# A conditional four-layer kernel: rotation tables in the expert loop, angles spread ahead of it, and tile-wise sums shared with GpSimd

## The chip, the cores and the metric

One core of one Trainium2 chip. The metric is device time in microseconds (us). The engines are TensorE (PE; its weight loads are listed as PEld), VectorE (DVE), ScalarE (ACT), GpSimd (POOL) and SyncE (SP, here only a DMA queue). Names such as DVEq are an engine's sequencer.

## The reference

x has 32 sequences (B) of 32 tokens (S) with 128 features (D), f32. Four layers run one after another; each sequence selects its own weights:

```python
# L0: adapter. hidden = gelu(x @ down_W.T + down_b); expert of the sequence (16 experts, 32x32);
#     + domain_emb; @ up_W.T + up_b; + residual; layer norm with gamma, beta
# L1: expert of the sequence (8 experts), 128 -> 512 -> 128, each with own biases, gamma, beta
h = gelu(x @ Wi[e] + bi[e]);  r = h @ Wo[e] + bo[e] + x;  x = layernorm(r) * gamma[e] + beta[e]
# L2: condition c of the sequence in (0, 1, 2) selects one of three branches
nr  = gelu(x @ w1_nr) @ w2_nr;   tsr = gelu(x @ w1_tsr) @ w2_tsr
sr  = gelu(gelu(x @ w1_sr) @ w2_sr) @ w3_sr          # biases left out here
x = layernorm(x + (nr, tsr, sr)[c]) * gamma + beta
# L3: rotation by two angles of the sequence; x0..x3 are features 4q..4q+3
out = [x0*ct + x1*st, -x0*st + x1*ct, x2*cp + x3*sp, -x2*sp + x3*cp]
```

## The kernel before

The 1024 tokens are eight tiles (t = 0 to 7) of 128 tokens. Every engine has its own instruction stream, written out by hand, with semaphores between them; each engine executes its stream strictly in order.

Layer 0 works on groups of tiles `GROUPS_0 = ((0,2,4,6), (5,7), (1,3))`: products into PSUM, squares and row sums (ScalarE, or `bn_stats` on VectorE for tiles 5 and 7), the inverse root as a power on GpSimd (L1178, L1180), scaling to z0 (L712 on ScalarE, L937 on VectorE), transposing on TensorE (L548), and gamma and beta with the copy to `x1T` (L726 ScalarE, L943 VectorE). `keep_warm(n)` (L449) issues n products that nobody reads; `L0_WAITS = (1, 0, 5)` of them follow the three groups of transposes.

Layer 1 sorts the sequences by expert on chip (a rank, a permutation `perm`, window starts) and then runs NW = 14 windows of four sequences with one expert each. For window w GpSimd gathers four 32-column blocks (`gather`, L1183, L1192) into `xs`; TensorE runs `up(w)` (L553, product L561), then `down(w-1)` (L566: transpose of the residual L571 and products L574), then `backT(w-3)` (L578, L582). ScalarE makes the GELU (L736). VectorE's loop (L997) has in iteration w: `norm_stats(w-1)` (L960, L961), `scatter(w-3)` (L975, gamma, beta and the write to the sorted-back place), the register loads of two windows when w is odd (L1003), `residual(w+1)` (L955), and `normalize(w-1)` (L968), which waits for the power that GpSimd makes of the variance (L1206, L1207). `down(w+1)` waits for normalize(w-1), whose input lay in the same bank. Each engine also has small tasks between windows.

The angles: theta and phi of each sequence become eight sines in sorted order (`sines_r`, L718). `spread` (L1199, GpSimd) and `spread_o` (L994, VectorE) arrange them by tile, and in window 1 TensorE sends them and the branch masks to all token partitions by three products (L592, L595, L598) in bank 1. ScalarE copies them to `holds` and `trig` (L743, L744).

Layer 2 runs on two halves of 512 columns, the second in two quarters: first layers (L611), second layer (L616, L617), masks with `holds` (`mask_2` and `mask_1` on VectorE, `mask` L1226 on GpSimd), then `last_layer(g)` (L619, L626 to L632) for groups of tiles `GROUPS_2 = ((0,1), (2,3), (4,5), (6,), (7,))`, token-major in PSUM. The tail of each tile: ScalarE squares with row sum (L774), GpSimd power (L1170), VectorE `l2_gamma` (L1034: u = psum * gamma), `l2_beta` (L1041: z = u * rstd + beta). Then the rotation: ScalarE makes y_a = z * cosine in two half products (`l2_cosines`, L783), VectorE y_b = swapped z * sine in two half products (`l2_sines`, L1052; GpSimd L1238 for tile 0; for tile 7 VectorE also makes y_a, L1055), and a sum y = y_a + y_b (L1069; GpSimd L1256 for tiles 4 and 5). Stores: SP queue for tiles 0, 2, 3 and three of four rows of 7; ScalarE queue for tile 4 and one row of 7; GpSimd's indirect DMA (`scatter_tile`, L1244) for tiles 1, 5, 6.

Of the kernel before, what the change touches and what calls it, by code (L numbers as in the profile page):

```python
# [33 lines left out]
P = 128  # L34
# [18 lines left out]
L0_WAITS = (1, 0, 5)  # L53
# [17 lines left out]
GROUPS_2 = ((0, 1), (2, 3), (4, 5), (6,), (7,))  # L71
LAST_BANK = (7, 0, 6, 2, 3)
POOL_SINES = 0
POOL_SUM = 2
# [7 lines left out]
QUARTER_OF = (0, 0, 1, 2, 2)  # L82
SP_ROWS = {0: range(BT), 2: range(BT), 3: range(BT), 7: range(BT - 1)}
ACT_ROWS = {4: range(BT), 7: range(BT - 1, BT)}
Y_COUNT = {0: 1, 1: 2, 2: 3, 3: 4, 6: 5, 7: 6}


def conditional_layers(nc, x, idx_domain, idx_expert, idx_cond, theta, phi,
# [5 lines left out]
    with ctx:  # L94
# [3 lines left out]
        def sem(name):  # L98
# [87 lines left out]
        trig = sb("trig", [P, 8, NT])  # L186
        holds = sb("holds", [P, 3, B])
# [31 lines left out]
        u2 = sb("u2", [P, NT, D])  # L219
        z2 = sb("z2", [P, NT, D])  # L220
        y_a = sb("y_a", [P, NT, D])
        y_b = sb("y_b", [P, NT, D])
# [20 lines left out]
        hold_r_ready, rank_order_psum, holds_ready, sines_r_ready = (  # L243
            sem("hold_r_ready"), sem("rank_order_psum"), sem("holds_ready"), sem("sines_r_ready"))
# [17 lines left out]
        z0T_psum, x1_ready = sem("z0T_psum"), sem("x1_ready")  # L262
# [20 lines left out]
        block = ctx.enter_context(nc.Block())  # L283

# [95 lines left out]
        def _(sp):  # L380
# [64 lines left out]
        def _(pe):  # L445
# [139 lines left out]
            for w in range(NW):  # L585
                e_next = window_expert(ENG.PE, w)
                up(w)
                if w == 1:
                    pe.wait_ge(ld_vec2, 16 * 7)
                    T.transpose(bank[1][:, 0:NR - R_NR], vec_rows2[:, :], ident[0:NR - R_NR, 0:NR - R_NR])  # L590
                    pe.wait_ge(hold_r_ready, 1)
                    T.matmul(bank[1][:, P:P + 3 * B], ones[:, :], hold_r.rearrange("b c r -> b (c r)"),  # L592
                             start=True, stop=True)
                    pe.wait_ge(spread_ready, 1)
                    T.matmul(bank[1][:, 2 * P:2 * P + 8 * NT], to_rows.rearrange("b r s -> b (r s)"),  # L595
                             spread.rearrange("b k t -> b (k t)"), start=True, stop=True)
                    pe.wait_ge(spread_o_ready, 1)
                    T.matmul(bank[1][:, 3 * P:3 * P + NT], to_rows.rearrange("b r s -> b (r s)"),  # L598
                             spread_o[:, :], start=True, stop=True).then_inc(rank_order_psum, 1)
# [19 lines left out]
            def last_layer(g):  # L619
# [3 lines left out]
                pe.wait_ge(w_last_ready, 1)  # L623
                for t in GROUPS_2[g]:
# [39 lines left out]
        def _(act):  # L664
# [35 lines left out]
            V.activation(sines[:, 4:8:2], ang[:, 2:4], ACT.Sin)  # L700
            V.activation(sines[:, 5:8:2], ang[:, 2:4], ACT.Sin, scale=-1.0).then_inc(sines_ready, 1)
# [28 lines left out]
            for w in range(NW):  # L730
# [3 lines left out]
                for c in range(NC1):  # L734
# [3 lines left out]
                    if c % 2:  # L738
                        last.then_inc(gelu_done, 1)
                if w == 1:  # L740
                    act.wait_ge(rank_order_psum, 1)
                    V.copy(vecT[:, R_NR:], bank[1][:, 0:NR - R_NR]).then_inc(small_ready, 1)
                    V.copy(holds.rearrange("p c r -> p (c r)"), bank[1][:, P:P + 3 * B]).then_inc(holds_ready, 1)  # L743
                    V.copy(trig.rearrange("p k t -> p (k t)"), bank[1][:, 2 * P:2 * P + 8 * NT]).then_inc(trig_ready, 1)  # L744
# [33 lines left out]
            def l2_cosines(g):  # L778

                for t in GROUPS_2[g]:  # L780
                    act.wait_ge(z2_ready, t + 1)
                    for a in range(2):
                        last = V.activation(pairs(y_a, t)[:, :, a, :], pairs(z2, t)[:, :, a, :], ACT.Copy,  # L783
                                            scale=trig[:, 2 * a, t:t + 1])
                    last.then_inc(ya_ready, 1)

# [5 lines left out]
            l2_cosines(0)  # L792
# [3 lines left out]
            l2_cosines(1)  # L796
            for g in (2, 3, 4):
                l2_squares(g)
            l2_cosines(2)
            l2_cosines(3)  # L800
# [488 lines left out]
```

## Time and profile before

| what | value |
|---|---|
| runs | 76.25, 76.4, 77.38 us; median 76.4 |
| profiled execution, its own time | 76.25 us |
| its span, first to last instruction | 74.5 us |
| TensorE granted clock, mean over the span | 0.968 of full |
| busy PE / DVE / ACT / POOL | 66.0 / 48.8 / 46.3 / 45.3 us |

The profile is one execution. Its span is 1.75 us shorter than the execution's own time. A busy share is an average: an engine with free time may still be late at one point, so the timelines and the chain of waits (the work that ended last, followed back through what released it) are read beside it. All times in rows are us from the span's start, durations in the grouped view in ns.

### The profile page before, as it was taken

What the parts mean: (1) busy time and instruction counts of PE and PEld (TensorE: products, weight loads), DVE (VectorE), ACT (ScalarE), POOL (GpSimd) and SP (SyncE); (2) the same over time, 40 slices, a digit from 0 to 9 for tenths busy, and PEclk for the clock granted to TensorE, in tenths of its full rate; (3) what the DMA queues carried; (4) which work ended last, traced back from release to release, by engine and by line L of the source; (5) the groups of instructions that cost most, each with busy time, mean ns of one, the idle gap of its engine ahead of it and who ended that gap; (6) DMA issues with size and microseconds to landing.
All of it is one profiled execution on the core that took longest, in us unless ns stands there. A gap on an engine that the chain in (4) does not pass through costs nothing.

```text
span 74.5 us, 2092 instructions
## 1 busy us (share of the span) xinstructions
PE 66.0 (89%) x482; PEld 57.6 (77%) x482; DVE 48.8 (66%) x177; ACT 46.3 (62%) x154; POOL 45.3 (61%) x146
## 2 busy tenths in 40 slices
PE   4999999999999999999999999999999999992000
PEld 4976596978889999999999999975447999991000
DVE  4998978572740456777777777766753096988920
ACT  0253699848799455666677766633737498697400
POOL 5994677165175277678888694442490085778870
PEclk9999999999999999999999999999999999999755
DMA  0690399997864366173435440000000000011132
GB/s 1 155 213 16 106 304 294 286 257 176 267 193 136 83 232 176 40 200 109 124 120 153 128 154 9 0 0 0 0 0 0 9 0 0 9 49 40 35 79 71
DMA packets 7924, 7.86 MB, mean 106 GB/s; under 512 B 1991, under 2 KB 5033, under 8 KB 7913
## 3 DMA queue, kind: packets, MB, share of 16 engines
q1 hardware_dynamic: 7156, 7.38, 35.2%
q10 hardware_dynamic: 660, 0.16, 1.3%
q0 software_dynamic: 96, 0.20, 0.9%
q8 instruction: 4, 0.07, 0.4%
q14 instruction: 8, 0.06, 0.3%
HBM read 7.21 MB, written 0.52 MB: 104 GB/s over the span
## 4 chain that ended last, share of the span: by engine, by line
PE 75%; DVE 8%; ACT 5%; issue 3%; POOL 3%; DVEq 2%; POOLq 0%
PE bank L561 17%; PE bank L574 17%; PE bank L611 8%; PE bank L453 5%; PE bank L497 3%; PE bank L502 2%; PE bank L466 2%; PE bank L571 2%; PE bank L582 2%; DVE y_b L1052 2%; DVE z L1041 2%; PE bank L616 2%; PE bank L617 2%; ACT y_a L783 1%; PE bank L534 1%
## 5 line engine op out<-in xcount | busy, mean ns | idle before, releaser
L736 ACT ACTIVATE hT<-bank,vecT 128x128 f32<-128x128 f32 x56 | 16.2, 368 | 8.5 <-PE bank L561 8.4
L561 PE MATMUL bank<-xs,wi_st 128*128 128x128 f32 x112 | 14.7, 276 | 0.2 <-POOL xs L1192 0.2
L574 PE MATMUL bank<-wo,hT 128*128 x112 | 14.8, 275 | 0.0
L561 PEld LDWEIGHTS bank<-xs,wi_st 128*128 128x128 f32 x112 | 13.5, 192 | 0.3 <-issue 0.3
L574 PEld LDWEIGHTS bank<-wo,hT 128*128 128x128 f32 x112 | 13.7, 192 | 0.0
L1192 POOL COPY xs<-x1T 128x32 f32 x54 | 8.9, 209 | 3.4 <-ACT x1T L726 2.4
L769 ACT ACTIVATE h<-bank,vecT 128x512 f32<-128x512 f32 (+1 forms) x13 | 7.5, 589 | 4.5 <-PE bank L611 3.2
L1207 POOL TENSOR_TENSOR rstd<-vpe,mhalf 128x1 f32<-128x1 f32 x14 | 8.1, 575 | 1.2
L453 PE MATMUL bank<-busy 128*128 128x128 f32 x44 | 7.7, 334 | 1.1 <-DVE busy L828 1.1
L1206 POOL TENSOR_SCALAR vpe<-mv 128x1 f32<-128x1 f32 x14 | 3.2, 226 | 8.9 <-DVE mv L961 8.9
L968 DVE TENSOR_SCALAR z<-bank,mv,rstd 128x128 f32<-128x128 f32 x14 | 5.7, 410 | 4.1 <-POOL rstd L1207 1.9
L453 PEld LDWEIGHTS bank<-busy 128*128 128x128 f32 x44 | 7.0, 243 | 1.2 <-DVE busy L828 1.1
L611 PE MATMUL bank<-x2T,w 128*128 128x512 f32 (+1 forms) x20 | 7.8, 507 | 0.0
L975 DVE TENSOR_SCALAR x2T<-bank,vecT 128x128 f32 x14 | 5.7, 410 | 2.4 <-PE bank L582 0.8
L1170 POOL TENSOR_TENSOR rstd<-sumsq,mhalf 128x2 f32<-128x2 f32 (+1 forms) x5 | 3.2, 644 | 5.2 <-ACT squares L774 5.2
L960 DVE BATCH_NORM_STATS2 st<-bank 128x6 f32<-128x128 f32 x14 | 4.1, 296 | 2.9 <-PE bank L574 2.8
L955 DVE TENSOR_SCALAR xrT<-xs,vecT 128x128 f32<-128x128 f32 x14 | 4.0, 287 | 1.9 <-issue 1.3
L611 PEld LDWEIGHTS bank<-x2T,w 128*128 128x128 f32 x20 | 3.6, 190 | 1.9 <-issue 1.7
L1226 POOL TENSOR_TENSOR h<-h,holds 128x512 f32<-128x512 f32 (+1 forms) x4 | 3.9, 995 | 1.5 <-ACT h L769 1.2
L783 ACT ACTIVATE y_a<-z,trig 128x64 f32<-128x64 f32 x14 | 3.9, 344 | 1.0 <-DVE z L1041 1.0
L1034 DVE TENSOR_TENSOR u<-bank,g2r 128x128 f32<-128x128 f32 x8 | 2.0, 286 | 3.8 <-ACT squares L774 3.0
L774 ACT ACTIVATE squares<-bank,root_eps 128x128 f32<-128x128 f32 x8 | 2.8, 357 | 1.7 <-PE bank L632 1.7
(192 smaller groups left out, 138.4 us busy)
## 6 DMA issues: line engine op xcount, KB each, us to landing
wi_st<-in_L_cond_Wi SPq DMA_DIRECT2D x14, 256.0 KB, 2.9
x_tok<-in_x SPq DMA_DIRECT2D x2, 256.0 KB, 3.9
out_x<-y SPq DMA_DIRECT2D x15, 16.0 KB, 1.4
w<-in_L_cond_w_sr SPq DMA_DIRECT2D x1, 128.0 KB, 3.6
w2s<-in_L_cond_w_sr SPq DMA_DIRECT2D x1, 128.0 KB, 3.0
out_x<-y ACTq DMA_DIRECT2D x5, 16.0 KB, 1.7
ew<-in_L_cond_expert_W ACTq DMA_DIRECT2D x1, 64.0 KB, 3.1
up_rows<-in_L_cond_up_W SPq DMA_DIRECT2D x1, 64.0 KB, 3.9
```

What stands on the lines that cost most here:

```text
L453: T.matmul(bank[b][:, 0:P], busy[:, :], busy[:, :], start=True, stop=True)
L561: last = T.matmul(up_chunk(w, c), wi_st[:, w % 3, c * P:(c + 1) * P], xs[:, w % NXS, :], start=True, stop=True)
L574: last = T.matmul(o, hT[:, w % 2, c * P:(c + 1) * P], wo[:, bass.ds(e, 1), c, :], start=False, stop=(c == NC1 - 1))
L611: T.matmul(bank[L2_BANK[h, k]][:, cols[0]:cols[1]], w1[:, k, :], x2T[:, h * HC + cols[0]:h * HC + cols[1]], start=True, stop=True).then_in ...
L736: last = V.activation(hT[:, w % 2, c * P:(c + 1) * P], up_chunk(w, c), ACT.Gelu, bias=vecT[:, bass.ds(e * NC1 + (R_BI + c), 1)])
L769: V.activation(dst, bank[L2_BANK[h, k]][:, cols], ACT.Gelu, bias=vecT[:, r:r + 1]).then_inc(l2_gelu, 1)
L783: last = V.activation(pairs(y_a, t)[:, :, a, :], pairs(z2, t)[:, :, a, :], ACT.Copy, scale=trig[:, 2 * a, t:t + 1])
L960: then(V.bn_stats(st1[:, w % 2, :], bank[6 + w % 2][:, 0:D]))
L968: V.tensor_scalar(z1[:, w % LAG, :], bank[6 + w % 2][:, 0:D], mv1[:, w % 2, 0:1], rstd1[:, w % 2, 0:1], ALU.subtract, ALU.mult).then_inc(z ...
L975: V.tensor_scalar(x2T[:, bass.ds(c, P)], bank[w % 2][:, 0:P], vecT[:, bass.ds(e + R_G1, 1)], vecT[:, bass.ds(e + R_BE1, 1)], ALU.mult, ALU ...
L1192: last = V.tensor_copy(xs[:, w % NXS, j * S:(j + 1) * S], x1T[:, bass.ds(c, S)])
L1207: V.tensor_tensor(rstd1[:, w % 2, :], vpe1[:, w % 2, :], mhalf[:, 0:1], ALU.pow).then_inc(rstd1_ready, 1)
```

## The change

1. The spreading. The three spreading products move from window 1 to a place behind the last z0 transposes, into bank 7, and wait for VectorE's x1T of tiles 4 and 6 (`x1_even_ready`). The warm products there fall from 5 to 2. `spread` on GpSimd moves ahead of the wait for the window columns, `spread_o` on VectorE ahead of z0 of tiles 5 and 7. ScalarE makes one copy of 168 columns (`by_token`) after the GELU of window 0, in place of two after that of window 1; `down(1)` waits for it.
2. Tables. Four buffers are made in iterations 3 to 12 of VectorE's loop, five steps for each half of the tiles, each on 128x512 elements: turn[0] = gamma * cosines, turn[1] = gamma * sines, base = beta * cosines, be_sin = beta * sines, base += be_sin with neighbours swapped.
3. The tail. Instead of gamma, beta, cosines, sines and sum, VectorE makes parts = psum (read twice) * turn (256 elements), total = parts[0] + parts[1] with neighbours swapped, and y = total * rstd + base. GpSimd makes the total of tiles 4 and 5. ScalarE has only the squares. The groups become ((0,1), (2,3), (4,), (5,), (6,), (7,)); tile 5 gets bank 1. scatter of tile 1 moves ahead of GpSimd's second power. Tile 7 is stored two rows by SP and two by ScalarE.

The diff, cut to its core:

```diff
-L0_WAITS = (1, 0, 5)
+L0_WAITS = (1, 0, 0)
+LAST_WAIT = 2
-GROUPS_2 = ((0, 1), (2, 3), (4, 5), (6,), (7,))
-LAST_BANK = (7, 0, 6, 2, 3)
+GROUPS_2 = ((0, 1), (2, 3), (4,), (5,), (6,), (7,))
+LAST_BANK = (7, 0, 6, 1, 2, 3)
+POOL_SUMS = (4, 5)
-SP_ROWS = {0: range(BT), 2: range(BT), 3: range(BT), 7: range(BT - 1)}
-ACT_ROWS = {4: range(BT), 7: range(BT - 1, BT)}
+SP_ROWS = {0: range(BT), 2: range(BT), 3: range(BT), 7: range(BT // 2)}
+ACT_ROWS = {4: range(BT), 7: range(BT // 2, BT)}
+        def angles(k, ts):
+            return trig[:, k:k + 4, ts].rearrange("p k t -> p t k")[:, :, None, :].to_broadcast([P, HALF, D // 4, 4])
+        def all_tiles(v):
+            return v.rearrange("p (q f) -> p q f", f=4)[:, None, :, :].to_broadcast([P, HALF, D // 4, 4])
+        def swapped(v):
+            return v.rearrange("p (m f) -> p m f", f=2)[:, :, ::-1]
...
                 keep_warm(L0_WAITS[g], 2)
+            spread_psum = bank[7][:, 2 * P:2 * P + 3 * B + 9 * NT]
+            pe.wait_ge(x1_even_ready, 1)
+            pe.wait_ge(hold_r_ready, 1)
+            T.matmul(spread_psum[:, 0:3 * B], ones[:, :], hold_r.rearrange("b c r -> b (c r)"), start=True, stop=True)
+            pe.wait_ge(spread_ready, 1)
+            T.matmul(spread_psum[:, 3 * B:3 * B + 8 * NT], to_rows.rearrange("b r s -> b (r s)"),
+                     spread.rearrange("b k t -> b (k t)"), start=True, stop=True)
+            pe.wait_ge(spread_o_ready, 1)
+            T.matmul(spread_psum[:, 3 * B + 8 * NT:], to_rows.rearrange("b r s -> b (r s)"),
+                     spread_o[:, :], start=True, stop=True).then_inc(rank_order_psum, 1)
+            keep_warm(LAST_WAIT, 2)
...
             def down(w, e):
                 pe.wait_ge(xr_ready, w + 1)
+                if w == 1:
+                    pe.wait_ge(trig_ready, 1)
...
+                if w == 0:
+                    act.wait_ge(rank_order_psum, 1)
+                    V.copy(by_token[:, :], bank[7][:, 2 * P:2 * P + 3 * B + 9 * NT]).then_inc(trig_ready, 1)
...
             blocks = window_blocks(ENG.DVE, 0)
+            dve.wait_ge(tile_consts, 1)
+            dve.wait_ge(order_c_ready, 1)
+            V.scalar_tensor_tensor(spread_o[:, :], tile_less_rank[:, :], order_c[:, 0:1], of_tile[:, :], ALU.add, ALU.mult
+                                   ).then_inc(spread_o_ready, 1)
             dve.wait_ge(rstd_ready, 2)
...
+            def table_step(n, ts):
+                if n == 0:
+                    dve.wait_ge(trig_ready, 1)
+                    dve.wait_ge(ld_rows, 32)
+                if n < 2:
+                    V.tensor_tensor(turn[:, ts, n, :].rearrange("p t (q f) -> p t q f", f=4),
+                                    all_tiles(g2r), angles(4 * n, ts), ALU.mult)
+                elif n < 4:
+                    dst = (base, be_sin)[n - 2]
+                    made.append(step(V.tensor_tensor(dst[:, ts, :].rearrange("p t (q f) -> p t q f", f=4),
+                                                     all_tiles(be2r), angles(4 * (n - 2), ts), ALU.mult)))
+                else:
+                    after(made[-1])
+                    flat = base[:, ts, :].rearrange("p t d -> p (t d)")
+                    made.append(step(V.tensor_tensor(flat.rearrange("p (m f) -> p m f", f=2),
+                                                     flat.rearrange("p (m f) -> p m f", f=2),
+                                                     swapped(be_sin[:, ts, :].rearrange("p t d -> p (t d)")), ALU.add)))
...
                 if w + 1 < NW:
                     residual(w + 1, blocks[w + 1][0])
+                if 3 <= w < 13:
+                    table_step((w - 3) % 5, slice((w - 3) // 5 * HALF, ((w - 3) // 5 + 1) * HALF))
                 if w >= 1:
                     normalize(w - 1)
...
+            def l2_turn(g):
+                dve.wait_ge(last_psum, g + 1)
+                dve.wait_ge(sumsq_ready, L0_SUMS + g + 1)
+                after(made[-1])
                 for t in GROUPS_2[g]:
+                    last = V.tensor_tensor(parts[:, t, :, :], tile2(t)[:, None, :].to_broadcast([P, 2, D]),
+                                           turn[:, t, :, :], ALU.mult)
...
+                    summed[t] = step(V.tensor_tensor(total[:, t, :].rearrange("p (m f) -> p m f", f=2),
+                                                     parts[:, t, 0, :].rearrange("p (m f) -> p m f", f=2),
+                                                     swapped(parts[:, t, 1, :]), ALU.add))
...
+                    V.scalar_tensor_tensor(y[:, t, :], total[:, t, :], rstd[:, t:t + 1], base[:, t, :],
+                                           ALU.mult, ALU.add).then_inc(y_ready, 1)
...
+            l2_turn(1)
+            l2_sum(1)
             mask_2(1, 11, QUARTERS[1])
             mask_1(13, QUARTERS[1])
+            l2_norm(1)
+            l2_turn(2)
+            l2_turn(3)
+            l2_norm(2)
+            l2_turn(4)
+            l2_sum(4)
+            l2_norm(3)
+            l2_turn(5)
+            l2_sum(5)
+            l2_norm(4)
+            l2_norm(5)
...
+            pool.wait_ge(token_ready, 1)
+            scatter_tile(1)
             rstd_of(L0_SUMS + 1, GROUPS_2[1])
             mask(1, 0, 12, masked_0, QUARTERS[1])
+            rstd_of(L0_SUMS + 2, GROUPS_2[2])
+            sum_tile(4)
+            rstd_of(L0_SUMS + 3, GROUPS_2[3])
+            sum_tile(5)
+            for g in (4, 5):
                 rstd_of(L0_SUMS + g, GROUPS_2[g])
             scatter_tile(5)
             scatter_tile(6)
```

## Rows read from the trace of the kernel before

**Rows 1.** Windows view, expert loop: stretch, length, busy PE, PEld, DVE, ACT, POOL, clock, DMA.
```profile
30.00:48.00 18.00, 18.00 (x164) 18.00 (x163) 13.68 (x46) 12.18 (x47) 13.28 (x56) 1.00 0.35 106
```
**Rows 2.** Timeline, VectorE, two windows of the loop: start, duration, engine line op tiles.
```profile
38.63 0.30 DVE L960 BATCH_NORM_STATS2 st<-bank 128x6 f32<-128x128 f32 x1
38.96 0.18 DVE L961 BATCH_NORM_AGGREGATE mv<-st 128x2 f32<-128x6 f32 x1
39.29 0.41 DVE L975 TENSOR_SCALAR x2T<-bank,vecT 128x128 f32 x1
39.62 0.28 DVE L955 TENSOR_SCALAR xrT<-xs,vecT 128x128 f32<-128x128 f32 x1
40.27 0.41 DVE L968 TENSOR_SCALAR z<-bank,mv,rstd 128x128 f32<-128x128 f32 x1 [0.38 <-issue]
40.64 0.30 DVE L960 BATCH_NORM_STATS2 st<-bank 128x6 f32<-128x128 f32 x1
...
41.89 0.29 DVE L955 TENSOR_SCALAR xrT<-xs,vecT 128x128 f32<-128x128 f32 x1 [0.17 <-issue]
42.31 0.41 DVE L968 TENSOR_SCALAR z<-bank,mv,rstd 128x128 f32<-128x128 f32 x1
```
**Rows 3.** Chain of waits ahead of the loop and in window 1: start, length, what.
```profile
18.17 0.62 DVE z L937 x2
...
22.95 0.30 PE bank L592 x2
...
23.45 0.18 PE bank L598 x2
```
**Rows 4.** Timeline, TensorE, the opening of one down product.
```profile
41.44 0.27 PE L571 MATMUL bank<-ident,xrT 128*128 128x128 f32 x1
```
**Rows 5.** Timeline of the tail, ScalarE, VectorE and GpSimd.
```profile
66.90 1.79 POOL L1170 TENSOR_TENSOR rstd<-sumsq,mhalf 128x2 f32<-128x2 f32 x3 [0.52 <-ACT squares L774]
...
67.57 0.37 ACT L774 ACTIVATE squares<-bank,root_eps 128x128 f32<-128x128 f32 x1 [0.41 <-PE bank L632]
67.84 0.19 ACT L774 ACTIVATION_READ_ACCUMULATOR squares<-bank,root_eps 128x1 f32 x1
...
70.72 0.48 DVE L1069 TENSOR_TENSOR y<-y_a,y_b 128x128 f32<-128x128 f32 x2
71.45 0.96 POOL L1245 DMA_INDIRECT out_x<-y,token_i  x1 [0.30 <-DVE y L1069]
```
**Rows 6.** Timeline, start of the loop, VectorE and GpSimd.
```profile
20.28 0.40 POOL L1192 COPY xs<-x1T 128x32 f32 x2 [2.44 <-ACT x1T L726]
...
20.84 0.31 DVE L955 TENSOR_SCALAR xrT<-xs,vecT 128x128 f32<-128x128 f32 x1 [0.24 <-POOL xs L1192]
...
21.07 0.21 DVE L994 SCALAR_TENSOR_TENSOR spread_o<-tile_less_rank,order_c,of_tile 32x8 f32<-32x8 f32 x1
```
**Rows 7.** Line view of L982 on VectorE: duration ns least/median/most, starts, shape.
```profile
L982 DVE TENSOR_TENSOR x2rT<-x2T,last_b x2: 684/732/781, 52.8 to 54.2; 128x512 f32<-128x512 f32 x2
```
**Rows 8.** Groups by line and shape: count, busy us, mean ns, idle before.
```profile
L1041 DVE SCALAR_TENSOR_TENSOR z<-u,rstd,be2r 128x128 f32<-128x128 f32 x8 | 3.4, 464 | 0.3 <-POOL rstd L1170 0.3
L1052 DVE TENSOR_TENSOR y_b<-z,trig 128x64 f32<-128x64 f32 x14 | 2.4, 231 | 0.0
...
L1069 DVE TENSOR_TENSOR y<-y_a,y_b 128x128 f32<-128x128 f32 x6 | 1.5, 284 | 0.1
L1055 DVE TENSOR_TENSOR y_a<-z,trig 128x128 f32<-128x128 f32 x1 | 0.4, 363 | 0.0
...
L1238 POOL TENSOR_TENSOR y_b<-z,trig 128x64 f32<-128x64 f32 x2 | 1.0, 506 | 0.0
L1256 POOL TENSOR_TENSOR y<-y_a,y_b 128x128 f32<-128x128 f32 x2 | 0.9, 480 | 0.2 <-DVE y_b L1052 0.2
```
**Rows 9.** Timeline, VectorE, the two runs of one mask product.
```profile
61.36 0.61 DVE L1075 TENSOR_TENSOR h<-h,holds 128x256 f32<-128x256 f32 x1
...
65.20 0.41 DVE L1075 TENSOR_TENSOR h<-h,holds 128x256 f32<-128x256 f32 x1
```

More of the change, by code:

```diff
@@ L185, in conditional_layers @@
         token_i = sb("token_i", [P, NT], i32)
-        trig = sb("trig", [P, 8, NT])
-        holds = sb("holds", [P, 3, B])
+        by_token = sb("by_token", [P, 3 * B + 9 * NT])
         last_b = sb("last_b", [P, B])
@@ L283, in conditional_layers @@
         block = ctx.enter_context(nc.Block())
+        holds = by_token[:, 0:3 * B].rearrange("p (c r) -> p c r", r=B)
+        trig = by_token[:, 3 * B:3 * B + 8 * NT].rearrange("p (k t) -> p k t", t=NT)
+        row_of = by_token[:, 3 * B + 8 * NT:]
         def row(v):
@@ L589, in _ @@
                     pe.wait_ge(ld_vec2, 16 * 7)
[L590 to L599, printed above, removed]
+                    T.transpose(bank[1][:, 0:NR - R_NR], vec_rows2[:, :], ident[0:NR - R_NR, 0:NR - R_NR]
+                                ).then_inc(rank_order_psum, 1)
                 if w >= 1:
@@ L776, in l2_squares @@
                 last.then_inc(sumsq_ready, 1)
[L778 to L785, printed above, removed]
             for n in range(7):
@@ L1037, in l2_beta, with l2_sum @@
-            def l2_beta(g, gamma):
+                    last = V.tensor_tensor(parts[:, t, :, :], tile2(t)[:, None, :].to_broadcast([P, 2, D]),
+                                           turn[:, t, :, :], ALU.mult)
+                    if t in POOL_SUMS:
+                        last.then_inc(parts_ready, 1)
+                    else:
+                        multiplied[t] = step(last)
+            def l2_sum(g):
+                for t in GROUPS_2[g]:
+                    after(multiplied[t])
+                    summed[t] = step(V.tensor_tensor(total[:, t, :].rearrange("p (m f) -> p m f", f=2),
+                                                     parts[:, t, 0, :].rearrange("p (m f) -> p m f", f=2),
+                                                     swapped(parts[:, t, 1, :]), ALU.add))
@@ L1038, in l2_beta, with l2_norm @@
+            def l2_norm(g):
                 dve.wait_ge(rstd_ready, L0_SUMS + g + 1)
[L1039 removed]
                 for t in GROUPS_2[g]:
[L1041 to L1059 removed]
@@ L1234, in _, with sum_tile @@
             mask(1, 0, 9, masked_0, QUARTERS[0])
-            t = POOL_SINES
-            pool.wait_ge(z2_ready, t + 1)
-            for f in range(2):
-                last = V.tensor_tensor(pairs(y_b, t)[:, :, :, f], pairs(z2, t)[:, :, :, 1 - f],
-                                       trig2(f, t), ALU.mult)
-            last.then_inc(yb_ready, 1)
-            rstd_of(L0_SUMS + 1, GROUPS_2[1])
-            mask(1, 0, 12, masked_0, QUARTERS[1])
+            def sum_tile(t):
+                pool.wait_ge(parts_ready, POOL_SUMS.index(t) + 1)
+                V.tensor_tensor(total[:, t, :].rearrange("p (m f) -> p m f", f=2),
+                                parts[:, t, 0, :].rearrange("p (m f) -> p m f", f=2),
+                                swapped(parts[:, t, 1, :]), ALU.add).then_inc(total_ready, 1)
             def scatter_tile(t):
+                pool.wait_ge(y_ready, t + 1)
                 V.indirect_dma_start(out_rows, bass.IndirectOffsetOnAxis(ap=token_i[:, t:t + 1], axis=0),
```

149 lines of the change are left out of this document (41 added, 108 removed).

## Prediction

> **What bounds the kernel now.** I first read the windows view over the loop of expert windows, to see whether one engine is full: TensorE is busy 18.00 of 18.00 us at full clock, VectorE 13.68, GpSimd 13.28 [rows 1]. The loop therefore runs at TensorE's pace, and VectorE seems to have a quarter of its time free. The question is whether this free time can be used. Next the timeline of VectorE over two consecutive windows [rows 2]. From one `bn_stats` (L960) to the next it takes 40.64 - 38.63 = 2.01 us, TensorE's pace. The starts inside show what VectorE needs of it. An even window (38.63 to 39.62) takes 0.99 us from the statistics to the residual (L955); an odd one, in which two windows' registers are loaded ahead of the residual, takes 41.89 - 40.64 = 1.25. After the residual VectorE waits, as normalize (L968) needs GpSimd's power; it starts 0.65 and 0.42 us behind the residual. The true slack is there, a few tenths per window, because the sequencer's work (dynamic addresses, register loads, the wait between statistics and aggregate) does not show as busy.
>
> Then the chain of waits and TensorE's timeline, for what hides what. The chain before the loop goes over VectorE's z0 of tiles 5 and 7 at 18.17, and in the second window over the three spreading products [rows 3]. In the loop, normalize at 40.27 ends at 40.68, and the down product that waits for it (the transpose L571 opens it) starts at 41.44 [rows 2, 4]: 0.76 us, of which I take 0.15 for semaphore and weight load, so VectorE may be 0.6 us late before TensorE stands. Last the tail: after TensorE's final product, the squares of tile 7 start at 67.57, its y about 70.9 (the second of two sums in the entry at 70.72), and GpSimd's last scatter, which ends the chain, starts at 71.45 [rows 5].
>
> **Part 1, the spreading moves ahead of the loop.** Removed from the second window: L592, L595, L598, on the chain from 22.95 to 23.45 + 0.18, so 0.68 us [rows 3]. Their new place lies behind the last z0 transposes, where TensorE only runs five warm products until xs arrives; three of these go, which pays for most of 0.68. GpSimd's spread (L1199) moves into its idle 2.44 us ahead of xs [rows 6]. So both cost nothing; without that cover it would be at most 0.68 for the products and 0.3 for the spread. Not free is VectorE's spread_o: it moves in front of the z0 at 18.17, which is on the chain [rows 3]. It takes 0.21 [rows 6], and an instruction behind another starts some 0.08 before that one's end (0.31 long at 20.84, next at 21.07, 0.23 later [rows 6]). I take +0.15 us, bounds 0.13 and 0.25. z0T, x1T, xs and the first up product move with it. ScalarE's two copies to holds and trig become one between the GELUs of windows 0 and 1; it waits for products long done, and down(1), which now waits for it, comes two products later. Front: -0.68 + 0.15 = -0.53 us, bounds -0.4 and -0.6. If a weight load for the fourth or fifth window is late for the earlier demand, this gain is lost on the spot; part 2 then swallows the difference.
>
> **Part 2, ten table steps on VectorE in windows 3 to 12.** Each is an elementwise instruction of 128x512 f32 with both inputs in SBUF: eight products of gamma or beta with the angles and two sums with neighbours swapped. The same shape is in the trace: L982, whose two runs took 684 and 781 ns [rows 7], the longer one beside GpSimd's masks. With 0.08 of overlap a step holds the queue 0.60 to 0.70. Eight steps read the angles with four elements far apart. The product of that form is L1055: 363 ns for 128 elements, where the plain sum L1069 takes 284 and the strided half L1052 231 for 64 [rows 8]. If its 0.08 is a cost per element, 512 elements pay 0.32 more (0.92); if per instruction, 0.08. Lower bound 0.60, upper 0.92; I take 0.70, the value with GpSimd at work, as the gather copies follow the power there.
>
> Now the queue. The step stands between residual and normalize. Residual to next instruction is 0.23 [rows 6], normalize to statistics 0.41 - 0.08 = 0.33 (0.37 is seen at 40.27, where the statistics still wait for the down product) [rows 2]. Even window: 0.99 + 0.23 + 0.70 + 0.33 = 2.25. Odd: 1.25 + 0.23 + 0.70 + 0.33 = 2.51. A pair takes 4.76 where TensorE takes 4.02. VectorE becomes the bound, by 0.74 per pair, 3.7 us over five pairs. Normalize of the eleventh iteration, for which the down product of window 12 waits, has all but the last even step (0.24): 3.46. The cover of 0.6 goes off once: **+2.9 us** on TensorE. With 0.60 it is 2.7 - 0.14 - 0.6 = 2.0; with 0.92 in eight steps and 0.60 in two (mean 0.86) it is 5.3 - 0.4 - 0.6 = 4.3. Behind the waiting normalize are the next statistics, then GpSimd's power, then z1's transpose; since aggregate and power take 1.64 us from the statistics (38.63 to 40.27 [rows 2]) and VectorE's own row up to normalize is now 1.92, the power is never last. After the loop TensorE's order is full again, so nothing is caught up.
>
> **Part 3, the tail.** Removed for each tile: gamma, beta, two half products on VectorE, two on ScalarE, a sum. New: one 256-element product `turn` (0.42, between 284 ns for 128 and 684 for 512 [rows 7, 8]), one swapped sum (0.28, as L1069), one scale-and-add (L1041, 464 ns as a mean [rows 8]; 0.35 is taken, as half of its runs are beside GpSimd and the last one is not). For tile 7: squares at 67.57, their sum read out by 67.84 + 0.19 = 68.03 [rows 5]; turn, sum and norm with waits 68.15 + 0.45 + 0.35 + 0.35 = 69.3. GpSimd's queue: its three powers took 1.79 (0.60 each) from 66.90 [rows 5], and a contiguous sum takes 0.46 (L1256 [rows 8]). Now tile 4's power starts at about 65.4, as ScalarE no longer has cosines before the squares; power 5, sum 5, power 6, power 7 run back to back from 66.7 to 68.85. So y of tile 7 is there at about 69.4, before 71.2. The end is GpSimd's, though: scatter 5 stands behind power 7 and starts about 69.1 (0.3 to start), scatter 6 behind it at 69.1 + 1.0 + 0.3 = 70.4, before 71.45: **-1.0 us**. Tile 7's stores, two rows on SP and two on ScalarE in place of three and one, are issued by 70.9 and hidden behind it. scatter 1 now stands ahead of power 1 and a mask; power 1 starts 0.2 later, hidden since mask L1226 waited anyway. Bounds -0.2 (swapped sums at the pace of L1238, 506 ns for 64 elements where L1256 took 480 for 128 [rows 8]: 0.4 to 0.5 more each) and -1.3. The split of tiles 4 and 5 adds one semaphore wait, no instruction.
>
> **Sum.** -0.53 + 2.9 - 1.0 = +1.4 us. Profiled execution 76.25 (span 74.5 and 1.75 around it), so 77.6. The median of the runs shown is 76.4, 0.15 higher, which lies inside the range.
>
> **Rivals.**
> *Absorbed (faster).* The gaps of 0.15 (aggregate to scatter, L961 to L975) and 0.26 (register loads of odd windows) could be filled while a table step runs, if the sequencer works ahead. A pair is then 4.76 - 2x0.15 - 0.26 - 2x0.10 = 4.00, no more than TensorE's 4.02, and part 2 costs nothing: 76.25 - 0.53 - 1.0 = 74.7. It decides from a pair under 4.02 + 0.1. For it speaks the 13.68 of 18.00 busy [rows 1]; against it, that both gaps come after a wait for the same window's statistics (L960 to L961), which the sequencer cannot pass, however early the table step was handed over. Chance 0.15.
> *Slow steps.* Either the angles' reading costs 0.6 ns per element (part 2 at +4.3: 79.0), or GpSimd and VectorE slow each other. L1075 with two SBUF inputs took 0.61 beside GpSimd's products and 0.41 alone [rows 9]: 0.2 more. At 0.20 above 0.60 in each step, part 2 costs 5x(3.10 + 1.60 - 4.02) - 0.34 - 0.6 = 2.5 at least, more when GpSimd's power is slowed too, by 0.2 in ten windows: 4.5, 79.2. Chance 0.25 together.
> The Trainium skill (GPSIMD Engine Reference, 8. Key points) says that GpSimd shares its SBUF interfaces with VectorE, with contention where a VectorE instruction has two SBUF inputs; this speaks against the change, which adds ten such, and the pair of L1075 agrees.
> *Slow sums on GpSimd.* The two swapped sums at L1238's pace; tail gain 0.2 only: 78.4. For it: the order of neighbours reversed is in no row. Chance 0.1.
>
> **Numbers.** Forecast 77.6 with chance 0.5 (its own range 76.7 to 78.2, from the step at 0.60 and 0.76), absorbed 0.15, slow steps 0.25, slow sums 0.1. About 2% is what a measurement can tell from no change, 1.5 us here: under 74.9 or over 77.9. Faster: most of absorbed, 0.13. Slower: slow steps 0.25, two thirds of slow sums, a fifth of the forecast, 0.42. Same 0.45. The range 75.2 to 79.3 leaves out most of absorbed and little above.
>
> **What would show it.** Part 1: no L592 product in the second window, z0 of VectorE 0.15 later, the second window's down product 0.5 earlier. Part 2: L975 to L975 at 2.25 and 2.51 alternately, TensorE with gaps in front of L571 whose releaser is normalize, ten new VectorE instructions of 0.68 to 0.78. Part 3: last squares to last scatter 2.8 in place of 3.9. The prediction is wrong if TensorE still has no gap from 30 to 48 us (then the queue has slack that the starts do not show), or if the steps take 1.0 us.

## The result, and the profile after

| | before | after |
|---|---|---|
| median, us | 76.51 (76.25 to 77.38) | 80.88 (80.61 to 81.27) |
| profiled execution, us | 76.25 | 80.85 |
| its span, us | 74.5 | 79.1 |
| busy PE / DVE / ACT / POOL, us | 66.0 / 48.8 / 46.3 / 45.3 | 69.0 / 55.3 / 42.7 / 51.2 |

The kernel became slower: ratio 1.056 [1.050, 1.061]. Ratios are taken from fast executions only, those within 1.5% of the fastest one of the same kernel. The forecast was 77.6 us with a range up to 79.3; the result lies outside it.

The windows view of the kernel after, over the stretch of [rows 1] (same columns), shows what the prediction called its main sign:

```profile
30.00:48.00 18.00, 16.50 (x131) 15.12 (x130) 15.81 (x43) 10.23 (x40) 15.86 (x48) 1.00 0.37 105
```

TensorE now stands still for 1.50 of 18.00 us and gets through 131 products where it did 164. GpSimd's busy time rose by 2.6 us although nothing was added to it there. VectorE's timeline shows the windows that answer to [rows 2]:

```profile
36.56 0.30 DVE L956 BATCH_NORM_STATS2 st<-bank 128x6 f32<-128x128 f32 x1
36.89 0.18 DVE L957 BATCH_NORM_AGGREGATE mv<-st 128x2 f32<-128x6 f32 x1
37.22 0.41 DVE L971 TENSOR_SCALAR x2T<-bank,vecT 128x128 f32 x1
37.55 0.28 DVE L951 TENSOR_SCALAR xrT<-xs,vecT 128x128 f32<-128x128 f32 x1
37.74 1.05 DVE L995 TENSOR_TENSOR be_sin<-be2r,by_token 128x512 f32<-128x512 f32 x1
38.71 0.40 DVE L964 TENSOR_SCALAR z<-bank,mv,rstd 128x128 f32<-128x128 f32 x1
39.03 0.29 DVE L956 BATCH_NORM_STATS2 st<-bank 128x6 f32<-128x128 f32 x1
39.35 0.18 DVE L957 BATCH_NORM_AGGREGATE mv<-st 128x2 f32<-128x6 f32 x1
39.68 0.41 DVE L971 TENSOR_SCALAR x2T<-bank,vecT 128x128 f32 x1
40.27 0.29 DVE L951 TENSOR_SCALAR xrT<-xs,vecT 128x128 f32<-128x128 f32 x1 [0.18 <-issue]
40.47 0.68 DVE L1000 TENSOR_TENSOR base<-base,be_sin 128x512 f32<-128x512 f32 x1
41.07 0.40 DVE L964 TENSOR_SCALAR z<-bank,mv,rstd 128x128 f32<-128x128 f32 x1
```

The order and the gaps are the forecast ones (0.66 us from aggregate to residual in an even window, 0.92 in an odd one), but the step at 37.74 holds the queue for 38.71 - 37.74 = 0.97 us, not 0.70. The one at 40.47, a sum, holds it 41.07 - 40.47 = 0.60. The groups by line and shape (count | busy us, mean ns | idle before) show which steps are long and who waits for them:

```profile
L991 DVE TENSOR_TENSOR turn<-g2r,by_token 128x512 f32<-128x512 f32 x4 | 4.2, 1054 | 0.0
L995 DVE TENSOR_TENSOR base<-be2r,by_token 128x512 f32<-128x512 f32 x2 | 2.2, 1078 | 0.0
L995 DVE TENSOR_TENSOR be_sin<-be2r,by_token 128x512 f32<-128x512 f32 x2 | 2.1, 1052 | 0.0
L1000 DVE TENSOR_TENSOR base<-base,be_sin 128x512 f32<-128x512 f32 x2 | 1.4, 684 | 0.0
L582 PE MATMUL bank<-ident,xrT 128*128 128x128 f32 x14 | 4.1, 294 | 2.4 <-DVE z L964 2.0
L1200 POOL COPY xs<-x1T 128x32 f32 x54 | 14.6, 314 | 3.4 <-ACT x1T L731 2.4 <-issue 0.7 <-DVE xrT L951 0.2
```

Eight of ten steps took about 1.05 us; the two sums took 684 ns, as L982 did in [rows 7]. L582 is the transpose that opens a down product (L571 in [rows 4]); its releaser is normalize. The gather copies' mean rose from 209 to 314 ns: they run beside the steps.

Four fixed points divide both profiled executions: TensorE's first transposes of x, the opening of down(0), TensorE's last backT, and ScalarE's last squares; the last stage goes to the span's end.

| stage, us | before | after | difference |
|---|---|---|---|
| up to the first transposes | 5.63 | 5.97 | +0.34 |
| to the opening of down(0) | 17.92 | 17.46 | -0.46 |
| to the last backT (the loop) | 29.68 | 35.12 | +5.44 |
| to the last squares | 14.34 | 14.42 | +0.08 |
| to the end (the tail) | 6.93 | 6.13 | -0.80 |

But for the first line, everything that was lost was lost in the loop. The first line is no part of the change: it varies from execution to execution with the time at which TensorE's clock rises (last section).

### The profile page after: what moved, and what is told of

Read it like the earlier page. It is cut to its first block, busy times and chain, and to the rows that moved or that the text cites. A ratio compares the mean times of both kernels' runs of the same rounds, so it can differ in the third digit from the quotient of the medians.

```text
span 79.1 us, 2055 instructions
## 1 busy us (share of the span) xinstructions
PE 69.0 (87%) x476; PEld 58.1 (73%) x476; DVE 55.3 (70%) x172; ACT 42.7 (54%) x139; POOL 51.2 (65%) x145
## 4 chain that ended last, share of the span: by engine, by line
PE 43%; DVE 23%; POOL 15%; issue 8%; POOLq 3%; DVEq 3%; ACT 2%
PE bank L451 6%; DVE z L964 5%; PE bank L614 4%; POOL rstd L1211 4%; DVE turn L991 3%; DVE st L956 3%; POOL vpe L1210 3%; POOLq L330 3%; PE bank L495 3%; PE bank L464 3%; POOL out_x L1248 3%; DVE base L995 3%; PE bank L570 2%; PE bank L585 2%; PE bank L500 2%
## 5 line engine op out<-in xcount | busy, mean ns | idle before, releaser
L1200 POOL COPY xs<-x1T 128x32 f32 x54 | 14.6, 314 | 3.4 <-ACT x1T L731 2.4
L585 PE MATMUL bank<-wo,hT 128*128 x112 | 15.6, 282 | 0.0
L451 PE MATMUL bank<-busy 128*128 128x128 f32 x38 | 7.1, 346 | 1.1 <-DVE busy L820 1.1
L451 PEld LDWEIGHTS bank<-busy 128*128 128x128 f32 x38 | 6.3, 251 | 1.2 <-DVE busy L820 1.1
L582 PE MATMUL bank<-ident,xrT 128*128 128x128 f32 x14 | 4.1, 294 | 2.4 <-DVE z L964 2.0
L1174 POOL TENSOR_TENSOR rstd<-sumsq,mhalf 128x1 f32<-128x1 f32 (+1 forms) x6 | 3.7, 626 | 3.7 <-ACT squares L780 3.6
L1052 DVE TENSOR_TENSOR parts<-bank,turn 128x256 f32<-128x256 f32 x8 | 3.1, 416 | 3.7 <-ACT squares L780 3.0
L1230 POOL TENSOR_TENSOR h<-h,by_token 128x512 f32<-128x512 f32 (+1 forms) x4 | 4.5, 1142 | 0.7 <-ACT h L775 0.7
```

What stands on the lines that cost most here:

```text
L451: T.matmul(bank[b][:, 0:P], busy[:, :], busy[:, :], start=True, stop=True)
L585: last = T.matmul(o, hT[:, w % 2, c * P:(c + 1) * P], wo[:, bass.ds(e, 1), c, :], start=False, stop=(c == NC1 - 1))
L1200: last = V.tensor_copy(xs[:, w % NXS, j * S:(j + 1) * S], x1T[:, bass.ds(c, S)])
```

## The experiments

Medians are compared within their own batch. Stages in the text are those of the table above, from the profiled execution.

**Is it the table steps at all?** The ten steps are left out; turn is filled with ones once, base with zeros.

```diff
-                if 3 <= w < 13:
-                    table_step((w - 3) % 5, ...)
```

> The changed kernel with the ten table steps left out of VectorE's loop; turn and base are only cleared, after the loop, where VectorE and GpSimd stand idle (so the last layer's gamma, beta and rotation are left out of the result). Theory: the whole loss is made by the ten steps in VectorE's queue, and spreading ahead plus the new tail are worth -0.5 and -0.8 us: 75.2 us where before is 76.5, TensorE without gaps from 30 to 48 us. Rival: the spreading or the new tail costs something too that the ten steps only cover: 76.5 or more.

Measured: 75.23 us, ratio 0.985 [0.979, 0.992]. TensorE is busy again for the whole of the stretch (windows view, columns as in [rows 1]):

```profile
30.00:48.00 18.00, 18.00 (x164) 18.00 (x163) 13.56 (x46) 12.19 (x47) 13.07 (x54) 1.00 0.39 106
```

The loop takes 29.69 us, the front (first transposes to down(0)) 17.46, the tail 6.1. The whole loss comes from the ten steps, and the expected 75.2 us (-0.5 and -0.8 for the rest of the change) stood.

**Is it the reading of the angles?** The same kernel with the angles laid out by tile, so that a run of four lies in 16 adjacent bytes. Only addresses change.

```diff
-        spread = sb("spread", [B, 8, NT])
+        spread = sb("spread", [B, NT, 8])
-        trig = ....rearrange("p (k t) -> p k t", t=NT)
+        trig = ....rearrange("p (t k) -> p t k", k=8)
```

> The changed kernel with the angles laid out by tile, so that the four that a step reads lie side by side; the same ten steps. Theory: reading four elements 32 bytes apart costs 0.7 ns per element, so the eight product steps fall from 1.05 to 0.68 us and the time by 8 x 0.37 = 3.0 us, to 77.9 us; TensorE still has gaps, as a pair of windows takes VectorE 3.36 + 2 x 0.60 = 4.56 us where TensorE needs 4.02. Rival: the runs of four and the repeated rows, or GpSimd at work beside it, make a step slow, wherever the angles lie: 1.05 us each and 80.9 us.

Measured: 77.94 us, 1.018 [1.011, 1.025]. VectorE's timeline, a product step with the instruction behind it, and a sum:

```profile
36.92 0.68 DVE L995 TENSOR_TENSOR be_sin<-be2r,by_token 128x512 f32<-128x512 f32 x1
37.52 0.40 DVE L964 TENSOR_SCALAR z<-bank,mv,rstd 128x128 f32<-128x128 f32 x1
...
39.28 0.68 DVE L1000 TENSOR_TENSOR base<-base,be_sin 128x512 f32<-128x512 f32 x1
```

The products are now as short as the sums and hold the queue 0.60, which was the prediction's lower bound. The layout alone is worth 80.88 - 77.94 = 2.9 us. This run also tries the queue model: for 0.60 the prediction works out +2.0 for part 2. Measured from the opening of down(0), that of down(12) comes at 26.02, before at 23.90: +2.12. The last backT comes at 32.16 in place of 29.68, +2.48; 0.36 are thus added behind the opening of down(12), in the kernel after too.

**The front alone.** The kernel before with part 1 only.

> The kernel before with the spreading ahead of the loop alone (part 1), old tail, no tables. Theory: three products (0.68 us) leave window 1, spread_o costs 0.15 to 0.2 on the chain: 0.45 to 0.5 us faster, 76.0 us where before is 76.5. Rival: the early start is lost in the loop on weight loads or GELUs: no change, 76.5.

Its edit is part 1 of the change's diff. Measured: 76.08 us over twelve runs, 0.994 [0.989, 0.999]; the front takes 17.46 in place of 17.92, loop and tail are unchanged (29.67, 6.93). Part 1 gives 0.46 us.

**From which distance on?** The contiguous kernel, in which each of the four products reads its own copy of the angles, with elements 1, 2, 4 and 8 apart.

```diff
+        far = [sb(f"far{m}", [P, NT, 8, m]) for m in (1, 2, 4, 8)]
-            return trig[:, ts, k:k + 4][:, :, None, :]...
+            return far[n][:, ts, k:k + 4, 0][:, :, None, :]...
```

> The changed kernel, but each of the four product steps of a half reads its angles from a copy of its own, in which neighbours lie 1, 2, 4 and 8 elements (4, 8, 16 and 32 bytes) apart, in this order of steps; ScalarE makes the copies in window 1. Theory: the cost grows with the distance: 0.68 us for 4 bytes and 1.05 for 32, the two between tell where it begins. Rival: all four take 1.05 us, as it is the runs of four that cost.

This run and the next two are single executions (79.53, 79.85 and 78.75 us); what is read of them is the length of the steps. VectorE's timeline, distances of 4, 8, 16 and 32 bytes in this order:

```profile
30.18 0.68 DVE L997 TENSOR_TENSOR turn<-g2r,far 128x512 f32<-128x512 f32 x1
32.28 0.68 DVE L997 TENSOR_TENSOR turn<-g2r,far 128x512 f32<-128x512 f32 x1
34.64 1.10 DVE L1001 TENSOR_TENSOR base<-be2r,far 128x512 f32<-128x512 f32 x1
37.15 1.05 DVE L1001 TENSOR_TENSOR be_sin<-be2r,far 128x512 f32<-128x512 f32 x1
```

The cost does not grow with the distance: 4 and 8 bytes cost nothing, 16 and 32 bytes about the same 0.37 us. This leaves two explanations, a threshold or multiples of 16 bytes; odd distances tell them apart (`m in (3, 5, 7, 9)`, so 12, 20, 28 and 36 bytes).

> e4 with neighbours 3, 5, 7 and 9 elements (12, 20, 28 and 36 bytes) apart. Theory: beyond 8 bytes each product step takes 1.05 us, whatever the distance. Rival: only distances that are a multiple of 16 bytes are slow, the four here take 0.68 us.

```profile
29.79 0.69 DVE L997 TENSOR_TENSOR turn<-g2r,far 128x512 f32<-128x512 f32 x1
31.89 1.07 DVE L997 TENSOR_TENSOR turn<-g2r,far 128x512 f32<-128x512 f32 x1
34.64 1.09 DVE L1001 TENSOR_TENSOR base<-be2r,far 128x512 f32<-128x512 f32 x1
37.14 1.05 DVE L1001 TENSOR_TENSOR be_sin<-be2r,far 128x512 f32<-128x512 f32 x1
```

Neither the theory nor the rival holds whole: 12 bytes are free, 20, 28 and 36 cost as much as 16. For runs of four it is a threshold, between 12 and 16 bytes. Last, the same with runs of two elements, 4, 12, 32 and 64 bytes apart (half of the rotation's angles are left out, so tables are incomplete):

```diff
-            return far[n][:, ts, k:k + 4, 0]...to_broadcast([P, HALF, D // 4, 4])
+            return far[n][:, ts, k:k + 2, 0]...to_broadcast([P, HALF, D // 2, 2])
```

> e4 with the angles read in runs of two instead of four (so features 2 and 3 of each four take the angles of 0 and 1, which leaves half of the rotation out), and distances of 1, 3, 8 and 16 elements (4, 12, 32 and 64 bytes) in this order of steps. Theory from e4 and e10: a distance over 8 bytes makes every step slow, 0.68 for the first and 1.05 or more for the three others. Rival, from L1052 of the kernel before (64 elements in runs of two 64 bytes apart: 216 ns, no more than a contiguous one by L1069's pace): a run of two costs nothing at any distance, all four take 0.68; the cost lies with runs of four.

```profile
30.89 0.69 DVE L997 TENSOR_TENSOR turn<-g2r,far 128x512 f32<-128x512 f32 x1
32.99 0.68 DVE L997 TENSOR_TENSOR turn<-g2r,far 128x512 f32<-128x512 f32 x1
35.35 0.73 DVE L1001 TENSOR_TENSOR base<-be2r,far 128x512 f32<-128x512 f32 x1
37.49 0.69 DVE L1001 TENSOR_TENSOR be_sin<-be2r,far 128x512 f32<-128x512 f32 x1
```

The rival was right: runs of two are free at any of these distances (the third step of the contiguous kernel took 0.73 too), and the loop takes 32.17 us where the contiguous kernel's takes 32.16. So the price belongs to short runs of four whose neighbours are 16 bytes or more apart: 0.37 us for 128 such runs per partition, 2.9 ns each. Why these runs cost and others don't is open.

**Where in the window?** The step behind normalize instead of before it.

```diff
-                if 3 <= w < 13: table_step(...)
                 if w >= 1:
                     normalize(w - 1)
+                if 3 <= w < 13: table_step(...)
```

> The changed kernel, each table step behind normalize in place of ahead of it. Theory of the queue: ahead of normalize a step fills the wait for GpSimd's power (0.4 us of it on average); behind it that wait comes on top, so a pair takes 2 x (1.65 + 0.33 + 0.90) = 5.8 us where it took 5.1 and the time is some 3 us more, about 84. Rival: it is normalize coming late that costs, not the sum of VectorE's work; with normalize ahead of the step TensorE's waits vanish, 77 or less.

Measured: 83.21 us, a single execution. VectorE and GpSimd in one window:

```profile
35.88 1.09 DVE L995 TENSOR_TENSOR base<-be2r,by_token 128x512 f32<-128x512 f32 x1
36.88 0.30 DVE L956 BATCH_NORM_STATS2 st<-bank 128x6 f32<-128x128 f32 x1
...
38.52 0.41 DVE L964 TENSOR_SCALAR z<-bank,mv,rstd 128x128 f32<-128x128 f32 x1 [0.38 <-issue]
```

```profile
35.41 0.65 POOL L1200 COPY xs<-x1T 128x32 f32 x4
36.05 1.09 POOL L1219 TENSOR_SCALAR bias_of<-by_token,vecT 128x32 f32<-128x32 f32 x1
```

The theory was right. The statistics now wait for the step, the power for the statistics and normalize for the power: normalize starts at 35.55, 38.52 and 41.52, so a window takes some 3.0 us, a pair 5.97. The change's place, where the step hides the power's 1.64 us, is the better one. The second fence shows GpSimd's side: an instruction of 0.29 us lasted 1.09, the length of the step beside it.

**Five steps out of the loop.** Contiguous angles; five steps in even windows only (there VectorE has more room, by the 0.26 of register loads), the other five after the loop where it waits for GELUs.

```diff
+                if w % 2 == 0 and 4 <= w < 13:
+                    table_step((w - 4) // 2, slice(0, HALF))
...
             mask_2(0, 5)
+            for n in range(5): table_step(n, slice(HALF, NT))
             l2_turn(0)
```

> Contiguous angles as in e2, and only the five steps of the first four tiles in the loop, one in every even window from 4 to 12; the other five in a row behind the loop, where VectorE waits 3.0 us for the squares of tiles 0 and 1. Theory of the queue: an even window takes 0.99 + 0.20 + 0.60 + 0.33 = 2.12 us of VectorE, an odd one 2.00 as the power bounds it, a pair 4.12 where TensorE needs 4.02; the 0.5 us of lateness over five pairs lies within the cover of 0.6, so the loop costs nothing and the time is that without tables, 75.3 us. Rival: ten steps cost the same wherever they stand: 77.9 as e2.

Measured: 75.82 us, 0.985 [0.981, 0.989]. The loop takes 29.94, nearly that of before:

```profile
30.00:48.00 18.00, 18.00 (x163) 17.97 (x162) 15.01 (x49) 12.02 (x47) 14.13 (x56) 1.00 0.39 106
```

The 0.5 us over the expectation are the loop's 0.25, which the expectation had at nothing, and the stage ahead of the first transposes, 6.00 us here against 5.69 in the kernel without tables. The same placement with the angles far apart:

> e5's places with the far-apart angles of the changed kernel. Theory of the queue: in the loop four steps of 0.97 and one of 0.60, an even window 2.49 us and an odd one 2.00, 0.47 late per pair, 1.9 in sum less the cover of 0.6: 1.3 us more than e5 (ratio 0.985); the five behind the loop take 4.5 us where 3.0 are free, which delays the first turn by 1.5 but not TensorE: 77.1 us. Rival: behind the loop too the time is on the chain, 78.6.

Measured: 79.77 us, 1.038 [1.031, 1.045], against 77.1 and 78.6 expected. The loop lost 1.54 us (31.48), about the 1.3 expected. The surprise is the stage behind it: 16.70 in place of 14.42. GpSimd and TensorE there:

```profile
66.84 2.27 POOL L1250 DMA_INDIRECT out_x<-y,token_i  x1 [2.60 <-DVE y L1075]
69.15 0.73 POOL L1176 TENSOR_TENSOR rstd<-sumsq,mhalf 128x2 f32<-128x2 f32 x1
69.85 0.61 POOL L1232 TENSOR_TENSOR h<-h,by_token 128x256 f32<-128x256 f32 x1
```

```profile
70.52 0.49 PE L635 MATMUL bank<-w_last_c,h 128*128 128x128 f32 x2 [1.82 <-POOL h L1232]
```

Five steps (four of 1.05 us, a sum of 0.69) delay y of tile 1; GpSimd's scatter of that tile waits 2.60 us for it and starts 1.05 us later, counted from the last backT, than with contiguous angles. The scatter itself then took 2.27 us in place of 1.24; why is not shown. Behind it in GpSimd's queue stands a mask for which TensorE waits 1.82. After this wait the granted clock fell to 0.50 (the lower level, 1.2 GHz, in the stretch from 71.8 to 72.5), which made TensorE's last products longer (two in 0.59 us where 0.39 is usual). The expectation had priced the delay only for VectorE. The change had moved that scatter to this place, and my prediction had called it hidden. It stays hidden only as long as VectorE is in time: in the kernel after it waited 1.73 us, and the stage lost 0.08.

**The tail.** From here on contiguous and split. First, VectorE makes the sums of tiles 4 and 5 instead of GpSimd.

```diff
-POOL_SUMS = (4, 5)
+POOL_SUMS = ()
```

> e5, and VectorE makes the sums of tiles 4 and 5 in place of GpSimd. Theory: the end is GpSimd's queue (power 5, sum 5, powers 6 and 7, then two scatters of 1.0 us each); without sums power 7 starts when the squares of tile 7 are read and the first scatter 0.55 us earlier: 74.75 us. Rival: VectorE is what ends last by now, its y of tile 7 comes 0.3 later with two sums more: no gain, 75.3.

Measured: 75.97 us, 0.989 [0.985, 0.994], where 74.75 was expected; the tail takes 6.02 against 6.08. GpSimd's powers are done early, but the scatter then waits for VectorE, whose y of tile 5 stands behind tile 6's products:

```profile
69.59 1.06 POOL L1252 DMA_INDIRECT out_x<-y,token_i  x1 [0.63 <-DVE y L1075]
70.95 0.96 POOL L1252 DMA_INDIRECT out_x<-y,token_i  x1 [0.30 <-issue]
```

The wait changed its owner and not its length. Next, that kernel with `spread_o` placed in VectorE's idle time ahead of its wait for layer 0's sums:

> e6, and spread_o moves from between the register loads and z0 to behind c_slot, where VectorE waits 0.26 us for TensorE. Theory: it was on the chain with 0.2 us (the loop's first product starts at 21.1 in place of 20.8): 74.5 us. Rival: the chain before the first product goes over the four warm products behind the spreading, not over z0: no gain, 74.75.

Measured: 75.16 us, 0.977 [0.973, 0.980], the lowest median of all versions, below both kernels. Its front takes 17.24 in place of 17.45: spread_o's place on the chain, priced at +0.15 in the prediction, cost 0.21. (Another 0.26 of the difference to the version before lie ahead of the first transposes.) Then y of tile 5 ahead of tile 6's products (`l2_norm(3)` directly behind `l2_sum(3)`):

> e7 with VectorE's y of tile 5 directly behind its sum, ahead of turn and sum of tile 6. Theory: in e7 GpSimd's first scatter of the end waits for that y (0.63 us idle, released by y at 68.5 to 68.8), which stands behind two instructions of tile 6; now it is there before power 7 ends, the scatter starts 0.45 us earlier and so does the last: ratio to before 0.971, 74.6 us. Rival: turn and y of tile 7 on VectorE end last, then nothing changes: 0.977.

Measured: 75.94 us, 0.980 [0.972, 0.988]. GpSimd's end:

```profile
69.27 1.06 POOL L1252 DMA_INDIRECT out_x<-y,token_i  x1 [0.18 <-issue]
70.83 0.96 POOL L1252 DMA_INDIRECT out_x<-y,token_i  x1 [0.50 <-DVE y L1075]
```

The first scatter no longer waits, the second now does, and the tail remains 5.99 us: no gain, as the rival said. Counted from the last squares, the last scatter starts at 2.82 us where it was 3.07, but y of the last two tiles starts at 2.20 where it was 1.99, and the last row stores with it, at 3.5 where it was 3.3. What the one queue gained, the other lost. Last, GpSimd's sums kept and `spread_o` early:

> e5 (GpSimd makes the sums of tiles 4 and 5) with spread_o behind c_slot, as in e7. Theory: spread_o's 0.21 us leave the chain ahead of the loop: 0.2 us less than e5, ratio 0.982. Rival: e7's gain over e6 (0.9893 to 0.9768) is all spread_o's place: ratio 0.973.

Measured: 76.17 us, 0.989 [0.982, 0.996]: not what either theory expected. Its profiled execution reached the first transposes at 6.46 us, 0.8 later than before, and these transposes themselves took 0.18 longer (0.78 against 0.60); that hides the front's gain (17.43 with them). Which of the last three is the best can't be told from their medians; their loops (29.94 or 29.95) and middles (14.41 or 14.42) are equal, and their tails differ by 0.2 at most.

## Why the prediction was wrong, point by point

- **What bounds the kernel, the true slack.** Right. Three quarters busy was no free quarter: even steps that hold the queue only 0.60 cost the loop 2.5 us.
- **Part 1.** Right: -0.53 was forecast, -0.46 measured twice (the whole change, and alone); spread_o cost 0.21 for 0.15.
- **Part 2, the cost of a table step: this step failed.** "I take 0.70" was the time for which a step holds the queue; eight of ten held it 0.97, two 0.60. The queue rule itself held: with 0.97 it gives 2.52 for an even window and 2.78 for an odd one, where statistics follow each other after 39.03 - 36.56 = 2.47 and, one window earlier, 2.77. Of the nine steps that the prediction's sum (3.46 - 0.6 = 2.86) counts, eight are 0.27 longer and one is 0.10 shorter: 2.86 + 2.16 - 0.10 = 4.92. Measured at the opening of down(12): 28.98 - 23.90 = +5.08 from that of down(0). This step of the prediction accounts for 2.1 of the 3.3 us between the forecast 77.6 and the profiled 80.85; the 0.36 of the next point and the 0.34 ahead of the first transposes are the largest of the rest.
- **Behind down(12), a term that was missing.** From down(12) to the last backT another 0.36 are lost, in the kernel after as in the contiguous one. The prediction ended its sum at down(12) and took the tenth step off with it ("all but the last even step"). But that step, in iteration 12, stands on the way to the last backT. The chain of waits of the kernel after goes over it and over the last normalize:

```profile
53.44 0.60 DVE base L1000
...
58.09 0.42 DVE z L964
...
58.55 0.33 PE bank L593
```

  From the step the chain goes over normalize, and then twice over statistics, power and normalize. VectorE leaves the loop late: the last statistics stand 1.91 us behind the opening of down(13) (1.37 before), and the last backT waits for normalize, which it did not before. The prediction's "nothing is caught up" let the lateness stay equal; it still grew.
- **The bound of this term.** The prediction had the right suspect, L1055's 0.08 us over the plain sum, and gave 0.92 for 512 elements as the upper bound. Read per run, 0.079 for 32 runs is 2.5 ns, close to the 2.9 measured; 4 x 0.079 + 0.684 gives 1.00 long and 0.92 held. The scaling was right and 0.05 short; what was wrong was to prefer the other end, a fixed cost, for which no row spoke. The chance of 0.25 for slow steps was too small. Its 79.0 was too low: it lacked the 0.36 behind down(12) and eight times 0.05, and it took the last step off at the mean of 0.86 (0.40), though that step is a sum of 0.60 (0.14).
- **Absorbed.** Refuted. With a step in every window the gaps are still 0.33 (aggregate to scatter) and 0.59 (scatter to residual, odd windows): the sequencer's work was not done ahead.
- **Contention.** The rival's sum has a slip: two windows without steps take 3.36 us (2.25 + 2.51 - 2 x 0.70), not 3.10, so steps of 0.80 would cost 3.8 us by its own rule, not 2.5. The copies on GpSimd rose from 209 to 314 ns in the mean. No term for them is needed: the queue sum closes within 0.2 us at down(12), with near angles and with far ones. The Trainium skill (GPSIMD Engine Reference, 8. Key points) says that GpSimd shares its SBUF interfaces with VectorE, with contention where a VectorE instruction has two SBUF inputs; the trace of the run with the step behind normalize agrees, with 0.29 us grown to 1.09 beside a step of 1.09. VectorE did not suffer: its steps kept 0.68 to 0.73 with near angles.
- **Slow sums on GpSimd.** Refuted: the swapped sums took 458 ns where L1256 took 480 [rows 8].
- **Part 3.** Right in size, -1.0 forecast, -0.80 measured, and in mechanism: the end is GpSimd's. Its timeline, last powers, sums and scatters:

```profile
72.10 0.46 POOL L1242 TENSOR_TENSOR total<-parts 128x128 f32<-128x128 f32 x1 [0.26 <-DVE parts L1052]
72.51 0.56 POOL L1174 TENSOR_TENSOR rstd<-sumsq,mhalf 128x1 f32<-128x1 f32 x1
73.04 0.46 POOL L1242 TENSOR_TENSOR total<-parts 128x128 f32<-128x128 f32 x1
73.45 1.14 POOL L1174 TENSOR_TENSOR rstd<-sumsq,mhalf 128x1 f32<-128x1 f32 x2
74.77 1.06 POOL L1248 DMA_INDIRECT out_x<-y,token_i  x1 [0.18 <-issue]
76.13 0.96 POOL L1248 DMA_INDIRECT out_x<-y,token_i  x1 [0.30 <-issue]
```

  The last squares to the last scatter took 76.13 - 72.97 = 3.2 us, forecast 2.8, before 3.9 [rows 5]. The prediction let the power of tile 5 start 0.87 us ahead of the last squares; it started 0.46 ahead (72.51), behind the sum of tile 4, which its list of GpSimd's queue did not name, and that sum's wait of 0.26 us for VectorE's parts.

## What to carry to other kernels

The free share of an engine is not free per window: count from start to start, with the sequencer's gaps, what a window takes of the queue, and place added work where the queue really stands (half of it in the shorter windows and half behind the loop cost 0.3 us here instead of 2.5). Lay the operands of an elementwise instruction so that its shortest runs are adjacent; a per-element surcharge seen in a small instruction scales to the large one. Before work is moved, look at what stands behind its consumers in other queues: one scatter waiting for a late tile stopped TensorE for 1.8 us. And follow the last added instruction to the end of the stage, not to the last point at which its engine is waited for in the loop.

## What the runs showed of the hardware that was not expected

- VectorE, a 128x512 f32 product with both inputs in SBUF, one of them broadcast in runs of four: 0.68 us with neighbours up to 12 bytes apart, 1.05 to 1.10 from 16 to 36 bytes. Runs of two: 0.68 to 0.73 up to 64 bytes.
- While such a step runs, a GpSimd instruction can last about as long as the step: 0.29 us became 1.09 beside a step of 1.09, and four gather copies took 0.65 us without and, in one window of the kernel after, 1.50 us beside a step. The reverse exists too: a mask of 256 elements on VectorE, 0.42 us alone, took 0.84 beside GpSimd's mask.
- TensorE's clock rises at a different time in each execution. The first transposes began between 5.46 and 6.52 us in the profiled executions, in kernels that differ only behind that point. TensorE is not idle ahead of them: the same two products of 512 columns start within 0.03 us of each other and take 1.13 us in one and 2.04 in the other (kernel before, and the split one with far angles):

```profile
4.66 1.13 PE L466 MATMUL bank<-ew,pick 128*128 128x512 f32 x2
4.69 2.04 PE L464 MATMUL bank<-ew,pick 128*128 128x512 f32 x2
```

  The second of them took 0.59 and 1.06 us. The first clock record of the trace, a granted clock of 1.00 (2.4 GHz), comes at 4.87 us in the first and at 6.93 in the second, so about half the pace, that of 1.2 GHz, lasted longer there. Ahead of it TensorE had run its warm products from 1.09 us on in both. x's load does not explain it: its first half landed 4.0 us after its issue both in a kernel whose transposes began at 5.80 and in the one with 6.52. The 1.06 us between the extremes are as large as the effects of the last experiments, so these are read from stages and not from medians.
